# Conv taps ordered by kernel row, evictions first, the channel mix run ahead, and three sets of transfers given to other queues

## The chip, the cores and the metric

The kernel runs on one core of one Trainium2 chip. The metric is device time in microseconds (us): the median of several executions, lower is better. One execution was also recorded by the hardware profiler; stretches and gaps below are read from it.

## The reference

The input x has 16 images of 64 channels and 224 x 224 pixels in float32. Two layers are applied:

```python
x = x + conv3x3(_gn(x)) + bias0                  # masked weights; _gn normalises groups of 2 channels over the whole image
z = _gn(x)
x1, x2 = z[:, :16], z[:, 16:]
x1 = dwconv(x1, w_1xk); x1 = dwconv(x1, w_kx1)   # depthwise, 31 taps along each axis
x = x + gelu(einsum('bchw,oc->bohw', concatenate((x1, x2)), w1) + b1)
```

Both normalisations need sums over a whole image before one pixel of it can be normalised.

## The kernel before, in words

**Tiling.** An image is cut into an upper and a lower half of 112 rows, one on partitions 0 to 63, the other on 64 to 127. A half is worked in 28 chunks (`CH`) of 4 rows. Tile `x1` holds the whole image after layer 0; `xt` holds seven incoming chunks; `zh` and `zl` are rings of four chunks with the normalised image split into a float16 part and a float16 remainder; `gt` (and `xs` for the last image) holds two output chunks; `xs` and `gt` also take the chunks of the next image that are only read for statistics.

**Phases.** `images` runs a phase per step. In `phase(n, mix, conv, stats)` three things go on at once: the mix of image n (1x1 channel matmul, GELU, sum with x, store), the 3x3 convolution of image n+1, and the statistics of image n+2 (`chunk_stats`). The first phase (n = -1) has no mix, phase 14 has no statistics, phase 15 has the mix alone. The phases of images 0 to 13 are a hardware loop. `between(n, ...)` lies ahead of each phase from 0: it closes the statistics of layer 1 (`group`, L864 to L882) and filters 16 channel planes (`SPLIT`) of 112 x 448 elements as matmuls against band matrices (`vertical`, `horizontal`).

**Names that the steps touch.** In a phase, loop j:
- TensorE (PE): `mix_chunk(j+1)` (8 matmuls, L561), then `conv_chunk(j+2)` (108 or more matmuls, L542). A conv waits for the chunk below it in `zh` and `zl` and for the eviction of conv j, which had its two PSUM banks.
- ScalarE (ACT): `norm(j+3)` (L358, L361) writes `zh` and `z32` of chunk j+3. Its ring slot holds chunk j-1, which conv j is the last to read, so it waits for all of conv j. Then `load_d` (L391, in loops 0, 4, 8, 12, 16: four chunks of filtered planes, 448 KB), `restore(j)` (L400: the 16 unfiltered channels of chunk j back into `x1` once the mix has read the filtered ones), `gelu` (L427, L429), half of `store(j-1)`, `save(j-1)` (L384: 16 channels of the convolved image to DRAM), `load_x`, `load_stats`.
- VectorE (DVE): `rest(j+3)` (L770, fills `zl`), `chunk_stats` (L667), `add(j)` (L796: GELU result plus x, needs `restore(j)`), `conv_out(j)` (L804, L807: evicts conv j into `x1`), `x1_stats(j)` (L815).
- SyncE (SP) issues the other half of the loads and stores; in `between` it loads the planes of `zt` (L318) and the statistics chunks, in turn.

Semaphores set the order between engines. Each engine runs its own list in order, so a wait holds back all that is written behind it.

Of the kernel before, what the change touches and what calls it, by code (L numbers as in the profile page):

```python
# [16 lines left out]
def conv_preact_kernel(nc, x, w_co, w_ci, bias0, cmask, imask, k_v, k_h, b_h, b_v, w1t, b1,  # L17
# [35 lines left out]
    with ExitStack() as ctx:  # L53
# [77 lines left out]
        conv_done, evac_done = sem("conv_done"), sem("evac_done")  # L131
# [82 lines left out]
        def store(eng, n, j, h):  # L214
            eng.wait_ge(sum_done, n * CH + j + 2)
            r = HH * h + BL * j
            eng.dma_start(out[n][:, r:r + BL, :], result(n, j)[halves[h]]).then_inc(o_out[j % 4], 16)

# [7 lines left out]
        def _(sp):  # L226
            def load_edge(m, h):
                sp.wait_ge(edge_z32[h], m)
                r = HH - h
                sp.dma_start(xe[halves[h], :], x[m][:, r, :]).then_inc(edge_in[h], 16)  # L230
# [38 lines left out]
            for k in range(SA0 + 2):  # L269
                load_stats(sp, 1, k, both)  # L270
# [12 lines left out]
            def phase(n, mix, conv, stats):  # L283
                m = n + 1
                ahead = SB if mix else SA0
                for j in range(CH):
                    if mix and j:
                        store(sp, n, j - 1, 1)
# [9 lines left out]
                    if stats and j + ahead + 2 < CH:  # L298
                        load_stats(sp, m + 1, j + ahead + 2, (0,))
# [4 lines left out]
                if mix:  # L304
                    store(sp, n, CH - 1, 1)

            def between(n, conv, stats):
# [7 lines left out]
                sp.wait_ge(saved, (n + 1) * 32 * CH)  # L315

                def load_plane(c):
                    sp.dma_start(zt[:, c % 4], s_dram[c:c + 1].rearrange("a (m p) w -> p (a m) w", m=2)  # L318
                                 ).then_inc(zt_in[c % 4], 16)
# [31 lines left out]
        def _(act):  # L351
            def norm(m, c):
                big = m * CH + c
                act.wait_ge(x_in[c % XS], 32 * (XU * m + c // XS + 1))
                act.wait_ge(conv_done, big + 1)
# [47 lines left out]
            def phase(n, mix, conv, stats):  # L403
                m = n + 1

                for j in range(CH):
# [9 lines left out]
                    if mix:  # L416
                        if j % DG == 0 and j // DG + 2 < CH // DG:
                            load_d(j // DG + 2)
                        restore(n, j)
                        if stats and j < 2:  # L420
                            act.wait_ge(stat_used, (m + 1) * CH + SB + 3)
# [521 lines left out]
```

## Time and profile before

| what | us |
|---|---|
| median of 3 runs (4736.9 to 4739.53) | 4738.5 |
| the profiled execution, its own time | 4753.3 |
| its span | 4751.4 |
| PE busy | 3589.9 (76%) |
| DVE busy | 3185.6 (67%) |
| ACT busy | 2156.5 (45%) |
| granted TensorE clock, mean | 0.887 |

Busy times are sums over the span, where all engines work beside each other; none of them fills it. "Granted clock" is the share of full speed that TensorE was given. The stages differ, so the sections below read them apart.

### The profile page before, as it was taken

What the parts mean: (1) busy time and instruction counts of PE and PEld (TensorE: products, weight loads), DVE (VectorE), ACT (ScalarE), POOL (GpSimd) and SP (SyncE); (2) the same over time, 40 slices, a digit from 0 to 9 for tenths busy, and PEclk for the clock granted to TensorE, in tenths of its full rate; (3) what the DMA queues carried; (4) which work ended last, traced back from release to release, by engine and by line L of the source; (5) the groups of instructions that cost most, each with busy time, mean ns of one, the idle gap of its engine ahead of it and who ended that gap; (6) DMA issues with size and microseconds to landing.
All of it is one profiled execution on the core that took longest, in us unless ns stands there. A gap on an engine that the chain in (4) does not pass through costs nothing.

```text
span 4751.4 us, 149686 instructions
## 1 busy us (share of the span) xinstructions
PE 3589.9 (76%) x60162; PEld 2566.6 (54%) x60162; DVE 3185.6 (67%) x4936; ACT 2156.5 (45%) x2845; POOL 30.5 (1%) x36
## 2 busy tenths in 40 slices
PE   2887878688786887868778786887868778687874
PEld 1564555555565565555655555564555655555561
DVE  6767767586675766758577675766757677575662
ACT  1334445444454444545444453544535444454544
POOL 0000000000000000000000000000000000000000
PEclk9998989899898998989889898988989889898985
DMA  8768687786877778687786877868687786876656
GB/s 210 183 154 202 168 209 189 185 209 166 212 181 190 204 181 207 172 205 199 192 205 165 214 188 186 210 169 209 177 201 199 191 204 162 206 195 149 153 141 171
DMA packets 414675, 892.63 MB, mean 188 GB/s; under 512 B 85316, under 2 KB 209348, under 8 KB 410308
## 3 DMA queue, kind: packets, MB, share of 16 engines
q10 hardware_dynamic: 214272, 458.97, 38.3%
q1 hardware_dynamic: 199620, 423.09, 35.9%
q8 instruction: 507, 8.31, 0.7%
q14 instruction: 276, 2.26, 0.2%
HBM read 569.77 MB, written 311.95 MB: 186 GB/s over the span
## 4 chain that ended last, share of the span: by engine, by line
issue 90%; PE 3%; DMA 3%; DVE 1%; ACTq 1%; ACT 1%; SPq 1%; POOL 0%; POOLq 0%; DVEq 0%
PE ps L542 2%; DMA x<-s_x_split 1%; ACTq L400 1%; DMA gt<-in_x 1%; PE ps L630 1%; PE ps L632 0%; DVE gt L796 0%; DVE x L807 0%; SPq L237 0%; DMA zt<-s_x_split 0%; DMA s_dw_out<-dwt 0%; PE ps L561 0%; ACT xs L429 0%; DMA x<-s_dw_out 0%; ACTq L391 0%
## 5 line engine op out<-in xcount | busy, mean ns | idle before, releaser
L542 PE MATMUL ps<-zh,wt 64*64 64x448 f16 (+1 forms) x34560 | 1828.2, 365 | 588.9 <-DVE x L807 533.8
L542 PEld LDWEIGHTS ps<-zh,wt 64*64 64x64 f16 x34560 | 1262.4, 115 | 1290.6 <-issue 998.0
L358 ACT ACTIVATE zh<-xt,v 128x896 f16<-128x896 f32 x448 | 509.1, 1136 | 1740.7 <-PE ps L542 1389.3
L542 PE MATMUL ps<-zl,wt 64*64 64x448 f16 (+1 forms) x17280 | 873.8, 336 | 0.0
L796 DVE SCALAR_TENSOR_TENSOR gt<-gt,v,x 128x896 f32<-128x896 f32 x434 | 496.6, 1145 | 497.5 <-DMA x<-s_x_split 435.9
L770 DVE TENSOR_TENSOR zl<-z,zh 128x896 f16<-128x896 f32 x448 | 486.3, 1086 | 458.5 <-ACT z L361 456.0
L542 PEld LDWEIGHTS ps<-zl,wt 64*64 64x64 f16 x17280 | 610.4, 106 | 176.2
L561 PE MATMUL ps<-x,w1n 64*64 64x448 f32 x3584 | 476.8, 596 | 294.1 <-DMA x<-s_dw_out 149.4
L807 DVE SCALAR_TENSOR_TENSOR x<-ps,v,xt 64x448 f32<-64x448 f32 x896 | 612.4, 683 | 13.4
L429 ACT ACTIVATE gt<-ps,v 64x448 f32<-64x448 f32 x868 | 546.3, 629 | 11.1
L815 DVE BATCH_NORM_STATS2 st<-x 128x6 f32<-128x448 f32 x896 | 516.5, 618 | 15.5
L361 ACT ACTIVATE z<-xt,v 128x896 f32<-128x896 f32 x448 | 501.3, 1119 | 0.0
L667 DVE BATCH_NORM_STATS2 st<-xs 128x6 f32<-128x448 f32 (+1 forms) x692 | 395.0, 615 | 59.9 <-DMA xs<-in_x 59.2
L889 DVE TENSOR_TENSOR dwt<-ps,dbias 112x448 f32<-112x448 f32 x256 | 159.2, 622 | 295.1 <-PE ps L632 155.6
L561 PEld LDWEIGHTS ps<-x,w1n 64*64 64x64 f32 x3584 | 147.5, 142 | 383.9 <-issue 353.2
L453 ACT ACTIVATE zt<-zt,bc 112x448 f32<-112x448 f32 x256 | 191.5, 759 | 298.9 <-DMA zt<-s_x_split 272.1
L804 DVE SCALAR_TENSOR_TENSOR x<-ps,v,xt 128x448 f32<-128x448 f32 x448 | 306.1, 683 | 15.0
L427 ACT ACTIVATE gt<-ps,v 128x448 f32<-128x448 f32 x434 | 269.8, 622 | 81.4 <-PE ps L561 40.6
L630 PE MATMUL ps<-toe,zt 112*112 112x127 f32 x1024 | 236.5, 317 | 91.5 <-ACT pa L459 50.9
L630 PE MATMUL ps<-toe,pa 112*112 112x127 f32 x1024 | 210.5, 288 | 42.0 <-DVE dwt L889 41.0
L630 PEld LDWEIGHTS ps<-toe,zt 112*112 112x112 f32 x1024 | 171.6, 206 | 112.2 <-ACT pa L459 71.1
L632 PE MATMUL ps<-toe,zt 112*112 112x127 f32 x1024 | 224.3, 305 | 0.0
(95 smaller groups left out, 1426.9 us busy)
## 6 DMA issues: line engine op xcount, KB each, us to landing
xs<-in_x SPq DMA_DIRECT2D x478, 224.0 KB, 4.4
xt<-in_x SPq DMA_DIRECT2D x454, 224.0 KB, 3.5
xt<-in_x ACTq DMA_DIRECT2D x442, 224.0 KB, 3.7
out_y<-gt ACTq DMA_DIRECT2D x434, 224.0 KB, 3.5
out_y<-gt SPq DMA_DIRECT2D x434, 224.0 KB, 3.3
s_x_split<-x ACTq DMA_DIRECT2D x896, 56.0 KB, 3.4
zt<-s_x_split SPq DMA_DIRECT2D x256, 196.0 KB, 6.2
s_dw_out<-dwt ACTq DMA_DIRECT2D x256, 196.0 KB, 3.4
```

The lines of the kernel that those rows point to most:

```text
L358: nc.scalar.activation(zh[:, ring(c), 1:W + 1], xt[:, c % XS], ACT.Identity, bias=col(NB1), scale=col(R1)).then_inc(zh_done, 1)
L361: nc.scalar.activation(z32[:, c % 2], xt[:, c % XS], ACT.Identity, bias=col(NB1), scale=col(R1)).then_inc(z32_done, 1)
L429: ins = nc.scalar.activation(flat(g[halves[h], 2:4]), ps[halves[1 - h], b + 1, 0:N], ACT.Gelu, bias=v[halves[h], BU:BU + 1], scale=1.0)
L542: ins = nc.tensor.matmul(ps[tile_of(h, g), conv_bank(c) + g, e * W:(e + rows) * W], wt[halves[h], hl, 3 * ky + kx, :], zz[halves[h], row:r ...
L561: ins = nc.tensor.matmul(ps[tile_of(h, g), mix_bank(n, j) + g, 0:N], w1n[halves[h], :], x1[halves[h], r:r + 2, :], start=True, stop=True)
L630: nc.tensor.matmul(o[:, m * H:m * H + BAND], planes[0][:, m * HH:(m + 1) * HH], band[:, PAD:TW], start=(m == 0), stop=False, skip_group_ch ...
L667: ins = dve_.bn_stats(st1[:, bass.ds(2 * k + r, 1), :].rearrange("p a s -> p (a s)"), chunk[:, 2 * r:2 * r + 2, :])
L770: dve_.tensor_tensor(zl[:, ring(c), 1:W + 1], z32[:, c % 2], zh[:, ring(c), 1:W + 1], ALU.subtract).then_inc(zl_done, 1)
L796: dve_.scalar_tensor_tensor(result(n, j), result(n, j), col(B0), x1[:, BL * j:BL * j + BL, :], ALU.add, ALU.add).then_inc(sum_done, 1)
L804: dve_.scalar_tensor_tensor(flat(x1[:, r:r + 2, :]), ps[:, b, 0:N], col(SOUT), flat(xt[:, j % XS, 0:2, :]), ALU.mult, ALU.add)
L807: ins = dve_.scalar_tensor_tensor(flat(x1[half, r + 2:r + 4, :]), ps[halves[1 - h], b + 1, 0:N], v[half, SOUT:SOUT + 1], flat(xt[half, j % ...
L815: ins = dve_.bn_stats(st2[:, 2 * j + r, :], x1[:, BL * j + 2 * r:BL * j + 2 * r + 2, :])
```

## The change

Four things are edited, and no arithmetic.

1. `conv_chunk` goes through the kernel's rows outermost (`rows`: 0, 1, 2, or 1, 0, 2 in every fourth chunk), with the three products (high, high, low) inside. When the taps of row 0 are done, which alone read chunk c-1, it raises a new semaphore `conv_top`; `norm` and `rest` wait for that and no longer for the whole conv. It starts without the chunk below and waits for that ahead of its last row of taps.
2. In a phase DVE evicts first (`conv_out(j)`, `x1_stats(j)`), then `rest(j+3)`, `add(j+1)`, `chunk_stats`; `add(0)` stands ahead of the loop.
3. The mix runs two chunks further ahead: PE does mixes 0 to 2 first, then conv j+2 and mix j+3 in turn. ACT does the GELU of j+1 at the end of loop j, behind `save`, `load_x` and `load_stats`, with `load_d` and `restore(j+1)` right ahead of it.
4. Both halves of each output store are issued by SP. The planes are loaded by ACT, four ahead and then one behind each `plane_turn`; SP issues the statistics loads of `between` without the planes in turn, and looks one chunk less far ahead.

```diff
@@ store: SP alone
+            def store(n, j):
+                sp.wait_ge(sum_done, n * CH + j + 2)
+                for h, half in enumerate(halves):
+                    r = HH * h + BL * j
+                    sp.dma_start(out[n][:, r:r + BL, :], result(n, j)[half]).then_inc(o_out[j % 4], 16)
...
@@ SP between phases
-                for c in range(4):
-                    load_plane(c)
-                for c in range(SPLIT - 4):
-                    sp.wait_ge(va_done, n * SPLIT + c + 1)
-                    load_plane(c + 4)
-                    if stats and c + 4 < SB + 2:
-                        load_stats(sp, n + 2, c + 4, both)
+                    for k in range(4, SB + 1):
+                        load_stats(sp, n + 2, k, both)
...
@@ ACT
             def norm(m, c):
-                act.wait_ge(conv_done, big + 1)
+                act.wait_ge(conv_top, big + 1)
...
+                if mix:
+                    gelu(0)
                 for j in range(CH):
...
-                    if mix:
-                        if j % DG == 0 and j // DG + 2 < CH // DG:
-                            load_d(j // DG + 2)
-                        restore(n, j)
...
-                        if j:
-                            store(act, n, j - 1, 0)
                     if conv and j:
                         save(m, j - 1)
...
-                    if stats and j + ahead + 2 < CH:
-                        load_stats(act, m + 1, j + ahead + 2, (1,))
+                    if stats and j + ahead + 1 < CH:
+                        load_stats(act, m + 1, j + ahead + 1, (1,))
+                    if mix:
+                        if j % DG == 0 and j // DG + 2 < CH // DG:
+                            load_d(j // DG + 2)
+                        if j + 1 < CH:
+                            gelu(j + 1)
...
             def between(n, conv, stats):
+                act.wait_ge(saved, (n + 1) * 32 * CH)
...
+                for c in range(4):
+                    load_plane(c)
...
                 for c in range(SPLIT):
                     plane_turn(c)
+                    if c + 4 < SPLIT:
+                        load_plane(c + 4)
@@ PE
+                rows = (1, 0, 2) if c % 4 == 0 else (0, 1, 2)
                 late = []
+                for q, ky in enumerate(rows):
+                    if q == 2 and c < CH - 1:
+                        at = turn(tails, NI * CH + ZL0 + 2)
+                        pe.wait_ge(zh_done, big + 2)
+                        wait_turn(zl_done, at, tails, 2 if c == CH - 2 else 1)
+                    for t, (hl, zz, ee) in enumerate(terms):
+                        for kx in range(3):
...
+                    if ky == 0:
+                        ins.then_inc(conv_top, 1)
...
                 if mix:
-                    mix_chunk(n, 0)
+                    for j in range(3):
+                        mix_chunk(n, j)
                 for j in range(CH):
-                    if mix and j + 1 < CH:
-                        mix_chunk(n, j + 1)
                     if conv and j + 2 < CH:
                         conv_chunk(m, j + 2)
+                    if mix and j + 3 < CH:
+                        mix_chunk(n, j + 3)
@@ DVE
+                if mix:
+                    add(0)
                 for j in range(CH):
                     if conv:
+                        conv_out(j)
+                        x1_stats(j)
                         if j + 3 < CH:
                             rest(m, j + 3)
...
+                    if mix and j + 1 < CH:
+                        add(j + 1)
                     if stats and j + ahead < CH:
                         chunk_stats(m + 1, j + ahead)
-                    if mix:
-                        add(j)
-                    if conv:
-                        conv_out(j)
-                        x1_stats(j)
```

On ScalarE in a phase with all three kinds of work, loop 4 before the change, from the norm's edge row to the next norm (a row in brackets waits for the semaphores named; ISA and REGISTER_ALU rows hold a wait or its count):

```order
L391 DMA x<-s_dw_out 16x3584 x2
L395 REGISTER_ALU
L400 DMA x<-s_x_split 16x896 [waits sum_done,mix_done]
L400 DMA x<-s_x_split 16x896
L427 ACTIVATE gt<-ps,v 128x448 [waits o_out2]
L429 ACTIVATE gt<-ps,v 64x448 x2
L217 ISA [waits sum_done]
L217 DMA out_y<-gt 64x896
L381 REGISTER_ALU
L384 DMA s_x_split<-x 16x896 [waits evac_done]
L384 DMA s_x_split<-x 16x896
L223 ISA [waits evac_done]
L223 DMA xt<-in_x 64x896
L209 REGISTER_ALU
L212 ISA [waits stat_used]
L212 DMA xs<-in_x 64x896
```

The same loop on ScalarE now:

```order
L372 DMA s_x_split<-x 16x896 [waits evac_done]
L372 DMA s_x_split<-x 16x896
L218 ISA [waits evac_done]
L218 DMA xt<-in_x 64x896
L209 REGISTER_ALU
L212 ISA [waits stat_used]
L212 DMA xs<-in_x 64x896
L379 DMA x<-s_dw_out 16x3584 x2
L383 REGISTER_ALU
L388 DMA x<-s_x_split 16x896 [waits sum_done,mix_done]
L388 DMA x<-s_x_split 16x896
L403 ACTIVATE gt<-ps,v 128x448 [waits o_out3]
```

The restore and the GELU stood ahead of the statistics load; they now stand behind it and behind its wait for `stat_used`, and the store has gone.

On VectorE, one loop with statistics before the change:

```order
L770 TENSOR_TENSOR zl<-z,zh 128x4x224 [waits z32_done,zh_done,conv_done]
L667 BN_STATS st<-xs 128x6 [waits s_in1]
L667 BN_STATS st<-xs 128x6
L794 REGISTER_ALU
L796 SCALAR_TENSOR_TENSOR gt<-gt,v,x 128x896 [waits r_in1,gelu_done]
L804 SCALAR_TENSOR_TENSOR x<-ps,v,xt 128x448 [waits conv_done,sum_done]
L807 SCALAR_TENSOR_TENSOR x<-ps,v,xt 64x448 x2
L813 REGISTER_ALU
L815 BN_STATS st<-x 128x6 [waits evac_done]
L815 BN_STATS st<-x 128x6
```

One such loop on VectorE now:

```order
L817 SCALAR_TENSOR_TENSOR x<-ps,v,xt 128x448 [waits conv_done,sum_done]
L820 SCALAR_TENSOR_TENSOR x<-ps,v,xt 64x448 x2
L826 REGISTER_ALU
L828 BN_STATS st<-x 128x6 [waits evac_done]
L828 BN_STATS st<-x 128x6
L783 TENSOR_TENSOR zl<-z,zh 128x4x224 [waits z32_done,zh_done,conv_top]
L807 REGISTER_ALU
L809 SCALAR_TENSOR_TENSOR gt<-gt,v,x 128x896 [waits r_in2,gelu_done]
L680 BN_STATS st<-xs 128x6 [waits s_in1]
```

The eviction of a conv no longer stands behind the remainder of the chunk three further on and behind the sum of its own chunk.

On TensorE, the first conv of a phase with mix now, with the mixes ahead of it:

```order
L573 MATMUL ps<-x,w1n 64x448 x4
L532 REGISTER_ALU [waits zh_done]
L496 REGISTER_ALU [waits evac_done,zl_done]
L551 MATMUL ps<-zh,wt 64x448 x24
L551 MATMUL ps<-zl,wt 64x448 x12
L551 MATMUL ps<-zh,wt 64x448 x24
L551 MATMUL ps<-zl,wt 64x448 x12
L496 REGISTER_ALU [waits zl_done,zh_done]
L551 MATMUL ps<-zh,wt 64x448 x24
L551 MATMUL ps<-zl,wt 64x448 x12
L496 REGISTER_ALU [waits gelu_done,d_in0]
L573 MATMUL ps<-x,w1n 64x448 x4
```

The same number of matmuls now stands in three blocks, with a second wait ahead of the third.

## Rows read from the trace of the kernel before

**Rows 1.** Windows: stretch, length, busy time per engine, granted clock, DMA share, GB/s.

```profile
1181.00:1219.00 38.00, 30.95 (x230) 28.72 (x229) 18.24 (x32) 13.96 (x25) 0.00 (x0) 0.91 0.94 246
1238.00:1365.00 127.00, 105.23 (x2000) 70.83 (x2000) 100.97 (x144) 62.77 (x81) 0.00 (x0) 0.92 0.79 208
```

**Rows 2.** Waits of the whole run: total us, times, longest.

```profile
PE ps L542 <- DVE x L807: 533.8, 296, 7.4
DVE gt L796 <- DMA x<-s_x_split: 435.9, 140, 15.3
```

**Rows 3.** Timeline, loop 23 of image 3: start, length, engine, line, in brackets idle time.

```profile
1408.25 1.14 ACT L358 ACTIVATE zh<-xt,v 128x896 f16<-128x896 f32 x1 [2.91 <-PE ps L542]
1409.43 0.78 ACTq L400 DMA_DIRECT2D x<-s_x_split  x2
...
1413.04 1.15 DVE L796 SCALAR_TENSOR_TENSOR gt<-gt,v,x 128x896 f32<-128x896 f32 x1 [1.27 <-DMA x<-s_x_split]
...
1414.22 0.68 DVE L804 SCALAR_TENSOR_TENSOR x<-ps,v,xt 128x448 f32<-128x448 f32 x1
...
1416.54 3.61 PE L542 MATMUL ps<-zh,wt 64*64 64x448 f16 x72 [0.82 <-DVE x L807]
```

**Rows 4.** Timeline, loops 2 and 3 of image 3: a loop in which VectorE never idles.

```profile
1253.97 0.68 DVE L804 SCALAR_TENSOR_TENSOR x<-ps,v,xt 128x448 f32<-128x448 f32 x1
...
1259.21 1.14 DVE L796 SCALAR_TENSOR_TENSOR gt<-gt,v,x 128x896 f32<-128x896 f32 x1
...
1260.38 0.68 DVE L804 SCALAR_TENSOR_TENSOR x<-ps,v,xt 128x448 f32<-128x448 f32 x1
```

**Rows 5.** Timeline, image 14: two conv starts, a mix between, the second without a wait.

```profile
4437.31 3.62 PE L542 MATMUL ps<-zh,wt 64*64 64x448 f16 x84 [1.25 <-DVE x L807]
4442.46 0.94 PE L561 MATMUL ps<-x,w1n 64*64 64x448 f32 x8
4443.21 2.09 PE L542 MATMUL ps<-zh,wt 64*64 64x448 f16 x40
```

**Rows 6.** Timeline, loop 4 of image 3: a restore issued behind a load of planes.

```profile
1262.05 0.78 ACTq L391 DMA_DIRECT2D x<-s_dw_out  x2
1262.99 0.87 ACTq L400 DMA_DIRECT2D x<-s_x_split  x2
...
1269.25 1.15 DVE L796 SCALAR_TENSOR_TENSOR gt<-gt,v,x 128x896 f32<-128x896 f32 x1 [2.76 <-DMA x<-s_x_split]
```

**Rows 7.** Page, DMA issues: count, KB each, median us from issue to landing.

```profile
zt<-s_x_split SPq DMA_DIRECT2D x256, 196.0 KB, 6.2
x<-s_x_split ACTq DMA_DIRECT2D x896, 56.0 KB, 2.8
xs<-in_x ACTq DMA_DIRECT2D x214, 224.0 KB, 4.8
```

**Rows 8.** Timeline, image 3: conv_out 15, end of conv 27, closing group, first plane.

```profile
1355.86 0.68 DVE L804 SCALAR_TENSOR_TENSOR x<-ps,v,xt 128x448 f32<-128x448 f32 x1
...
1440.52 0.26 PE L547 MATMUL ps<-el,wt 64*64 64x224 f16 x1
...
1456.86 0.38 PE L502 MATMUL ps<-mv,gavg 128*128 128x1 f32 x2
...
1471.67 0.62 DVE L889 TENSOR_TENSOR dwt<-ps,dbias 112x448 f32<-112x448 f32 x1 [5.10 <-PE ps L632]
```

**Rows 9.** Timeline, image 4's planes: one load and its use; the last of 16 planes.

```profile
1466.71 0.30 SPq L318 DMA_DIRECT2D zt<-s_x_split  x1
1469.22 0.76 ACT L453 ACTIVATE zt<-zt,bc 112x448 f32<-112x448 f32 x1 [0.27 <-DMA zt<-s_x_split]
...
1506.78 0.62 DVE L889 TENSOR_TENSOR dwt<-ps,dbias 112x448 f32<-112x448 f32 x1 [0.41 <-PE ps L632]
```

**Rows 10.** Timeline, image 14: conv_out 0 and the closing aggregate.

```profile
4385.42 0.68 DVE L804 SCALAR_TENSOR_TENSOR x<-ps,v,xt 128x448 f32<-128x448 f32 x1
...
4596.32 1.67 DVE L864 BATCH_NORM_AGGREGATE mv<-st 128x2 f32<-128x336 f32 x1
```

**Rows 11.** Timeline, image 15 (mix alone): the first and the last of 28 sums.

```profile
4652.26 1.15 DVE L796 SCALAR_TENSOR_TENSOR gt<-gt,v,x 128x896 f32<-128x896 f32 x1 [15.33 <-DMA x<-s_x_split]
...
4746.05 1.15 DVE L796 SCALAR_TENSOR_TENSOR xs<-xs,v,x 128x896 f32<-128x896 f32 x1 [0.59 <-ACT xs L429]
```

More of the change, by code:

```diff
@@ L212, in load_stats @@
                 eng.dma_start(stats_home(m, k)[halves[h]], x[m][:, r:r + BL, :]).then_inc(stats_sem(m, k), 16)
[L214 to L217, printed above, removed]
         def load_x(eng, m, c, hs):
@@ L268, in _ @@
             load_edge(0, 0)
-            for k in range(SA0 + 2):
+            for k in range(SA0 + 1):
                 load_stats(sp, 1, k, both)
@@ L286, in phase @@
                 for j in range(CH):
-                    if mix and j:
-                        store(sp, n, j - 1, 1)
+                    if mix:
+                        store(n, j)
                     if conv:
@@ L404, in phase, with gelu @@
                 m = n + 1
+                def gelu(j):
+                    restore(n, j)
+                    if stats and j < 2:
+                        act.wait_ge(stat_used, (m + 1) * CH + SB + 3)
+                    if last(n) and j >= 2:
+                        act.wait_ge(o_out[j % 4], 1 + 32 * (OU * n + j // 4))
+                    else:
+                        act.wait_ge(o_out[(j + 2) % 4], 1 + 32 * (OU * n + (j - 2) // 4 + 1))
+                    g, b = result(n, j), mix_bank(n, j)
+                    nc.scalar.activation(flat(g[:, 0:2]), ps[:, b, 0:N], ACT.Gelu, bias=col(BU), scale=1.0)
+                    for h in range(2):
+                        ins = nc.scalar.activation(flat(g[halves[h], 2:4]), ps[halves[1 - h], b + 1, 0:N],
+                                                   ACT.Gelu, bias=v[halves[h], BU:BU + 1], scale=1.0)
+                    ins.then_inc(gelu_done, 1)
+                if mix:
+                    gelu(0)
                 for j in range(CH):
@@ L440, in phase @@
                     ahead = SB if mix else SA0
-                    if stats and j + ahead + 2 < CH:
-                        load_stats(act, m + 1, j + ahead + 2, (1,))
-                if mix:
-                    store(act, n, CH - 1, 0)
+                    if stats and j + ahead + 1 < CH:
+                        load_stats(act, m + 1, j + ahead + 1, (1,))
[4 more added lines that the diff above has]
+                            gelu(j + 1)
                 if conv:
@@ L484, in _ @@
         def _(pe):
-            convs, mixes = pe.alloc_register("convs"), pe.alloc_register("mixes")
+            convs, tails, mixes = (pe.alloc_register(name) for name in ("convs", "tails", "mixes"))
             pe.reg_mov(convs, EV0 - 1)
+            pe.reg_mov(tails, ZL0 + 2)
             pe.reg_mov(mixes, 1)
```

62 lines of the change are left out of this document (23 added, 39 removed).

## The prediction

> **What bounds the kernel now.** The windows come first: in 127 us of a phase with mix, conv and statistics PE is busy for 105 and DVE for 101, the clock is at 0.92 and the DMA engines at 0.79 of their time [rows 1]. Nothing is full, so a chain of waits sets the pace. The waits say which: PE's convs wait 533.8 us in 296 places for the eviction L807, and DVE's sums wait 435.9 us for the restored channels [rows 2]. The timeline shows how they hang together [rows 3]: conv 23 ends at about 1408.1, mix 23 runs, only then may the restore go (1409.43), the sum starts at 1413.04 when it has landed, the eviction at 1414.22, and conv 25 at 1416.54. That is 8.4 us from the end of one conv to the start of the one after next, and PE has only conv 24 and a mix to fill it. Three floors lie below. PE: from 4437.31 to 4443.21 a conv and a mix took 5.90 us with no wait [rows 5]. DVE with statistics: 6.41 us per loop with no idle time between 1253.97 and 1260.38 [rows 4]; without statistics it is one pair less (about 1.1 us), 5.3. The loops in fact take more: conv_out 2 to conv_out 15 are 13 loops in 1355.86 - 1253.97 = 101.9 us, 7.84 each [rows 4, 8].
>
> **The change, term by term, for one image of the 14 with all three kinds of work.**
>
> *Order of taps, eviction first.* No matmul is added. The eviction now starts at the end of its conv and is done some 2.1 us later (1414.22 to PE's restart at 1416.54 is 2.3 with the handover), against 5.9 or more of conv and mix on PE. So the chain of rows 3 no longer holds PE, and the remainder for the third row of taps has a whole loop of slack. The new wait ahead of that row is satisfied early; the trace has no wait inside a conv. Its cost is bounded below by nothing and above by the 0.2 that passes between an eviction's end and the first weight load; I take 0.15 per conv, so PE's floor is 6.05.
>
> *Loops 2 to 14, with statistics: where the gain goes.* ScalarE's restore and GELU of j+1 now stand behind the statistics load, and that load waits until DVE has used chunk j+11, the very end of DVE's loop j-1. Call this moment E. From it: the load's issue 0.5, two restore issues 0.8 [rows 3]. The statistics load itself lands a median 4.8 after issue [rows 7], the restore right behind it, so at about E + 0.1 + 4.8 + 0.4 = E + 5.3. DVE meanwhile needs 6.41 - 1.15 - 1.1 = 4.2 us for eviction, image statistics and remainder, then idles 1.1, sums (1.15), does the statistics (1.1): a loop of 7.55. In loops 4, 8 and 12 the 448 KB of planes go ahead of the restore. Before, such a restore was issued at 1262.99 and landed at 1269.25, 6.3 later [rows 6]; now that clock starts at E + 1.45 and about 0.5 is added by the statistics load: E + 8.2, a loop of 10.5. So 10 x 7.55 + 3 x 10.5 = 107.0 against 101.9: **+5.1**. Bounds: a restore with nothing ahead of it takes 2.8 [rows 7], then the plain loop is 6.41 and the other perhaps 9.0, 91 in all (-11); if store, x load and statistics load of SP push every landing out by another 1.2, it is 8.75 and 11.7, 122.6 (+21). I take the middle since the load ahead of the restore has its median from this same crowded stretch.
>
> *Loop 15 to the end of conv 27.* No statistics load is left, ScalarE runs free, and DVE's 5.3 lies under PE's 6.05. Conv 17 starts 2.3 after conv_out 15 starts and takes 5.4; ten more steps of 6.05 and two small groups of the statistics (0.3 each) give 68.8 us. Before: 1440.78 - 1355.86 = 84.9 [rows 8]. **-16.1**, bounds -10 (steps of 6.6) and -18 (5.90). The plane load of loop 16 makes DVE late by some 3.5, but PE needs that eviction only two steps later.
>
> *End of conv 27 to the first plane.* Before 1471.67 - 1440.78 = 30.9: conv 0 of the next image at once, conv 1 only after the late eviction of 27, then the group at 1456.86 and 14.8 more [rows 8]. Now conv_out 27 starts with the conv's end, and the two convs run on end in about 11: 25.8. **-5.1** (-3 to -8).
>
> *Start of a phase.* One more mix (0.94 [rows 5]) is done in the dead time while PE waits for the first GELUs, but the GELU of chunk 1 stands behind a norm: **-1** (-4 to +3).
>
> *Planes.* Before, 15 steps from 1471.67 to 1506.78 take 35.1, 2.34 each [rows 8, 9], the DMA engines at 0.94 [rows 1]. ScalarE now issues the load of plane c+4 behind turn c and meets its norm behind turn c+1, so two steps must hold a landing and about 0.5 of issue and norm: step = (L + 0.5)/2. Alone a plane came in 2.5 (1466.71 to 1469.22 [rows 9]); behind the statistics the median was 6.2 [rows 7]. By this row the first is 1.5 per step and hidden under PE, the second 3.35. On its own queue only a store lies ahead of a plane, so I take L = 4.2, 2.3 per step: **-1**, with -4 and +15 as the ends. The two images without statistics, where nothing crowded the planes before, lose 3 each: **+6** together.
>
> The Trainium skill ("DMA: Bandwidth & Descriptors", section "Queues, rings and completion order") says that each DMA engine takes turns, a packet at a time, between the rows of queues that have work. By that rule a plane no longer stands behind statistics loads issued ahead of it, which is the side I lean to; a restore likewise stands only behind ScalarE's own load. No row here shows two queues apart.
>
> *Sum for 14 images*: 14 x (+5.1 - 16.1 - 5.1 - 1 - 1) = 14 x (-18.1) = -253.
>
> **The other phases.** Image 14 has no statistics and so no wait at E. From conv_out 0 to the aggregate it took 4596.32 - 4385.42 = 210.9 [rows 10]. Now 2.3 until conv 2 starts, 7 for it at the half clock (its start follows idle time), 25 steps of 6.15 and 3.4 for the last eviction and statistics: 166.5. **-44** (-30 to -50). In the first phase PE's step without mix is 5.1 and DVE's 5.3 with statistics, against loops that I read at 6 to 7; long gaps there belong to other transfers and stay: **-13** (0 to -30). In the last phase 27 steps took 93.8 us, 3.47 each [rows 11], because ScalarE waited for each sum to issue its half of the store, ahead of the next restore. Without that four restores can be under way; 0.66 MB per step at the 246 GB/s of rows 1 is 2.7, plus the late plane loads: about 2.85. **-17** (0 to -25). SP's two store issues of 0.5 fit under any of these steps.
>
> **Sum**: -253 + 6 - 44 - 13 - 17 = -321. The profiled execution took 4753.3, so 4432; it lay 14.8 above the median of the runs, so **4417**.
>
> **The rivals.**
>
> *The restores keep up* (chance 0.2). If a restore lands within DVE's 4.2 us, the loops with statistics fall to 6.41 to 7.0. For it: landings of 2.8 [rows 7] and a store less on ScalarE's queue. Against: the same bytes in less time, 208 GB/s x 7.84/6.41 = 254, which is about what the crowded planes stage moved at a share of 0.94 [rows 1]. With 91 us in place of 107 the time is 4417 - 14 x 16 = 4193; with 7.0 and 10, 100 us, it is 4319.
>
> *The transfers get in the way more* (0.17). With the upper bound of 122.6 us the time is 4417 + 14 x 15.6 = 4635. For it: the store, the x load and the statistics load all go out around E. Against: DMA share had 0.2 to spare in that stretch.
>
> *Slower: the planes starve* (0.06). One place, the 16 planes of each image. If a plane loaded by ScalarE needs 7.8, a quarter more than the 6.2 of [rows 7], a step is 4.15 and an image pays 15 x (4.15 - 2.27) = 28 more, 4417 + 395 = 4812. It decides from -321/14 = 22.9 per image, a step of 3.8, a landing of 7.1. For it: the median of 6.2 behind statistics loads, and SP's loads are now free of the planes' pace. Against: 2.5 when alone, and only 9 statistics chunks, some already landed, share the stretch.
>
> *Nothing changes* (0.02). The steps might turn out to be held by the same DMA landings throughout. Against: images without statistics move less and show the same pace.
>
> **How the numbers follow.** The forecast has 0.55, with its own range 4330 to 4520, from about 14 x 6 either way. The remaining 0.45 lies at 4190 to 4330 and 4520 to 4640, and beyond. A range of 4270 to 4590 leaves some 0.2 out. A difference below 0.2% could not be told from none. Slower 0.06, same 0.02, faster 0.92.
>
> **What would show it.** In the changed kernel's profile: PE's wait for the eviction small in loops 16 to 27 and in image 14, where conv starts stand 6.0 to 6.2 apart; in loops 2 to 14 DVE idle ahead of the sum for the restore in every loop, some 1 us, and 4 in every fourth; the waits of norm for PE nearly gone; planes at 2.2 to 2.4 per step; the granted clock up in the second part of a phase. Wrong would make it: PE waiting at the third row of taps, ScalarE too late with a GELU so that a mix holds PE, landings that grow with the load, or loops with statistics at 6.4.

## The result and the profile after

Before 4738.15 us, after **4876.14 us** (medians of 4 runs each; 4868.98 to 4886.62 after): ratio 1.0293, 95% interval [1.0274, 1.0312]. The change makes the kernel 2.9% slower where 4417 was forecast. The profiled execution took 4875.73, its span is 4873.8, and the mean granted clock fell from 0.887 to 0.872.

The waits of the changed kernel for the whole run (engine, line, what released it: total us, times, longest), against [rows 2]:

```profile
DVE gt L809 <- DMA x<-s_x_split: 855.0, 262, 7.6
PE ps L573 <- ACT gt L405: 714.1, 262, 6.8
...
ACT zh L346 <- PE ps L551: 103.8, 56, 7.9
```

PE's wait for the eviction (L820 now), 533.8 us before, is down to 24.9 us in 10 places, as intended. DVE's wait for the restored channels has doubled, from 435.9 in 140 places to 855.0 in 262, and PE's mix (L573) now waits 714.1 us for the GELU of the chunk it reuses the bank of, as often as DVE waits for the restore. DVE is busy for 3140.3 us, no more than before, so a chain through a transfer has replaced a chain through the eviction.

By stage, mean of the 14 images with mix, conv and statistics, from the times of the first plane (`dwt`), of the conv_outs of chunks 0, 2, 15 and 27, and of the closing aggregate:

| us | aggregate to plane 0 | planes 0 to 15 | to conv_out 0 | to conv_out 2 | conv_out 2 to 15 | 15 to 27 | to aggregate |
|---|---|---|---|---|---|---|---|
| before | 19.4 | 35.5 | 19.2 | 15.4 | 102.0 | 90.9 | 5.4 |
| after | 21.5 | 34.7 | 16.8 | 16.8 | 133.7 | 71.9 | 7.0 |

The whole loss is in one column, the 13 loops with a statistics load: +31.7 per image. Everything else together is -17.1.

Windows of the changed kernel, image 3: conv_out 2 to 15, then 15 to 27 (columns as in [rows 1]):

```profile
1282.00:1415.00 133.00, 95.69 (x1666) 63.87 (x1661) 82.86 (x120) 56.59 (x72) 0.00 (x0) 0.85 0.71 171
1415.00:1486.00 71.00, 67.67 (x1404) 50.11 (x1396) 66.41 (x100) 46.54 (x58) 0.55 (x1) 1.00 0.73 199
```

In the first stretch no engine is full and the DMA engines are *less* busy than before (0.71 at 171 GB/s, against 0.79 at 208). In the last one PE works 67.67 of 71 us at a granted clock of 1.00. The two halves of a phase differ in the statistics load and its use, and in the loads of planes (three in the first, one in the second), and run at 10.3 and 6.0 us per loop.

The low share of the first stretch is a mean over bursts. Its 40 slices of 3.3 us, in tenths of the DMA engines' time:

```profile
DMA  9739569944946937919980981974946982791895
```

The timeline of a loop in the first stretch, image 3, answers to [rows 3, 4]; here and below, rows that the reading doesn't need (PE's and its weight loads above all) are left out. Read the last three lines of each loop of DVE (sum L809, statistics L680, eviction L817) with ScalarE's queue (ACTq):

```profile
1331.31 1.14 DVE L680 BATCH_NORM_STATS2 st<-xs 128x6 f32<-128x448 f32 x2
1331.56 1.22 SPq L226 DMA_DIRECT2D out_y<-gt  x2
1332.37 0.67 DVE L817 SCALAR_TENSOR_TENSOR x<-ps,v,xt 128x448 f32<-128x448 f32 x1
1332.62 0.48 ACTq L212 DMA_DIRECT2D xs<-in_x  x1
1333.02 0.52 SPq L218 DMA_DIRECT2D xt<-in_x  x1
1333.25 1.25 ACTq L388 DMA_DIRECT2D x<-s_x_split  x2
1333.78 0.52 SPq L212 DMA_DIRECT2D xs<-in_x  x1
1334.55 0.63 ACT L403 ACTIVATE gt<-ps,v 128x448 f32<-128x448 f32 x1 [5.34 <-issue]
...
1336.70 1.77 PE L573 MATMUL ps<-x,w1n 64*64 64x448 f32 x8 [3.33 <-ACT gt L405]
...
1339.49 1.15 DVE L809 SCALAR_TENSOR_TENSOR gt<-gt,v,x 128x896 f32<-128x896 f32 x1 [2.87 <-DMA x<-s_x_split]
1340.56 1.15 DVE L680 BATCH_NORM_STATS2 st<-xs 128x6 f32<-128x448 f32 x2
1341.62 0.67 DVE L817 SCALAR_TENSOR_TENSOR x<-ps,v,xt 128x448 f32<-128x448 f32 x1
```

The two L680 end at about 1332.5: that is E. ScalarE then issues the statistics load (1332.62) and the restore (1333.25, two DMAs in 1.25), SP puts the store's two halves, an x load and a statistics load out within the same 2.7 us, and the sum starts at 1339.49, E + 7.0. Sum and statistics end 2.2 later, and that is the next E. The ring is E, load, restore, landing, sum, statistics, E: 9.25 us from eviction to eviction. PE only follows. The next loop has the load of planes (L379) in front as well:

```profile
1342.38 1.37 ACTq L379 DMA_DIRECT2D x<-s_dw_out  x2
1343.90 0.88 ACTq L388 DMA_DIRECT2D x<-s_x_split  x2
1352.55 1.15 DVE L809 SCALAR_TENSOR_TENSOR gt<-gt,v,x 128x896 f32<-128x896 f32 x1 [6.69 <-DMA x<-s_x_split]
1354.68 0.67 DVE L817 SCALAR_TENSOR_TENSOR x<-ps,v,xt 128x448 f32<-128x448 f32 x1
```

With E at 1341.7 the sum comes at E + 10.8, and the loop is 13.06 (eviction 1341.62 to 1354.68).

### The profile page after: what moved, and what is told of

Same layout as the page of the kernel before. It is cut to its first block, busy times and chain, and to the rows that moved or that the text cites. A ratio compares the mean times of both kernels' runs of the same rounds, so it can differ in the third digit from the quotient of the medians.

```text
span 4873.8 us, 150729 instructions
## 1 busy us (share of the span) xinstructions
PE 3639.0 (75%) x60162; PEld 2644.4 (54%) x60162; DVE 3140.3 (64%) x4937; ACT 2186.7 (45%) x2845; POOL 17.8 (0%) x36
## 4 chain that ended last, share of the span: by engine, by line
issue 91%; DMA 4%; PE 2%; DVE 1%; ACTq 1%; ACT 1%; SPq 1%; POOL 0%; POOLq 0%; DVEq 0%
DMA x<-s_x_split 2%; PE ps L551 1%; DMA gt<-in_x 1%; PE ps L643 1%; PE ps L645 1%; ACTq L388 0%; PE ps L573 0%; DMA zt<-s_x_split 0%; DVE st L680 0%; SPq L238 0%; DMA x<-s_dw_out 0%; ACT gt L405 0%; POOL v L325 0%; DVE gt L809 0%; ACTq L379 0%
## 5 line engine op out<-in xcount | busy, mean ns | idle before, releaser
L551 PE MATMUL ps<-zh,wt 64*64 64x448 f16 (+1 forms) x34560 | 1979.2, 358 | 84.5 <-issue 51.4
L551 PEld LDWEIGHTS ps<-zh,wt 64*64 64x64 f16 x34560 | 1323.8, 114 | 667.5 <-issue 369.0
L573 PE MATMUL ps<-x,w1n 64*64 64x448 f32 x3584 | 560.7, 697 | 875.6 <-ACT gt L405 714.1
L809 DVE SCALAR_TENSOR_TENSOR gt<-gt,v,x 128x896 f32<-128x896 f32 x434 | 498.6, 1149 | 1090.7 <-DMA x<-s_x_split 855.0
L551 PE MATMUL ps<-zl,wt 64*64 64x448 f16 (+1 forms) x17280 | 1116.4, 348 | 1.5 <-issue 1.5
L551 PEld LDWEIGHTS ps<-zl,wt 64*64 64x64 f16 x17280 | 672.8, 111 | 187.5 <-issue 23.3
L573 PEld LDWEIGHTS ps<-x,w1n 64*64 64x64 f32 x3584 | 136.3, 155 | 1045.3 <-issue 1027.9
L820 DVE SCALAR_TENSOR_TENSOR x<-ps,v,xt 64x448 f32<-64x448 f32 x896 | 611.7, 683 | 13.3
L680 DVE BATCH_NORM_STATS2 st<-xs 128x6 f32<-128x448 f32 (+1 forms) x692 | 394.4, 614 | 42.1 <-DMA xs<-in_x 41.7
L817 DVE SCALAR_TENSOR_TENSOR x<-ps,v,xt 128x448 f32<-128x448 f32 x448 | 301.1, 672 | 11.2 <-PE ps L559 2.4
```

What stands on the lines that cost most here:

```text
L551: ins = nc.tensor.matmul(ps[tile_of(h, g), conv_bank(c) + g, e * W:(e + nr) * W], wt[halves[h], hl, 3 * ky + kx, :], zz[halves[h], row:row ...
L573: ins = nc.tensor.matmul(ps[tile_of(h, g), mix_bank(n, j) + g, 0:N], w1n[halves[h], :], x1[halves[h], r:r + 2, :], start=True, stop=True)
L680: ins = dve_.bn_stats(st1[:, bass.ds(2 * k + r, 1), :].rearrange("p a s -> p (a s)"), chunk[:, 2 * r:2 * r + 2, :])
L809: dve_.scalar_tensor_tensor(result(n, j), result(n, j), col(B0), x1[:, BL * j:BL * j + BL, :], ALU.add, ALU.add).then_inc(sum_done, 1)
L817: dve_.scalar_tensor_tensor(flat(x1[:, r:r + 2, :]), ps[:, b, 0:N], col(SOUT), flat(xt[:, j % XS, 0:2, :]), ALU.mult, ALU.add)
L820: ins = dve_.scalar_tensor_tensor(flat(x1[half, r + 2:r + 4, :]), ps[halves[1 - h], b + 1, 0:N], v[half, SOUT:SOUT + 1], flat(xt[half, j % ...
```

## The experiments

Twelve kernels ran. **Theory A** is the ring above: ScalarE waits for E ahead of the restore, so the restore can't start before E and everything from E to the landing counts in full. **Theory B**: the transfers as such are too many or on the wrong queue, since stores, loads and planes changed places. All ratios are to the kernel before, run beside it; diffs are against the changed kernel, or against e1 where the name says so. e1 to e4, e5 to e8 and e9 to e12 each ran beside the kernel before at another time (its medians: 4738.56, 4743.63, 4759.75), so small differences between these groups are to be read from the ratios. The two stage columns come from one profiled execution each.

| kernel | median us | ratio [95%] | conv_out 2 to 15 | 15 to 27 |
|---|---|---|---|---|
| e1 load behind | 4198.01 | 0.8859 [0.8841, 0.8877] | 88.1 | 72.2 |
| e2 wait ahead, load behind | 4385.77 | 0.9262 [0.9234, 0.9291] | 100.6 | 73.1 |
| e3 load ahead, no wait | 4235.54 | 0.8952 [0.8922, 0.8982] | 91.1 | 72.0 |
| e4 stores shared | 5430.42 | 1.1469 [1.1445, 1.1493] | 136.0 | 90.8 |
| e5 = e1, planes on SP | 4165.84 | 0.8776 [0.8756, 0.8796] | 87.2 | 71.7 |
| e6 = e1, taps undone | 4433.71 | 0.9341 [0.9325, 0.9357] | 95.1 | 79.7 |
| e7 both loads behind | 4165.41 | 0.8787 [0.8770, 0.8804] | 83.1 | 71.1 |
| e8 x load ahead of store | 4777.46 | 1.0069 [1.0043, 1.0095] | 124.7 | 72.9 |
| e9 = e1, mix not ahead | 4770.32 | 1.0022 [0.9996, 1.0047] | 107.5 | 90.8 |
| e10 = e1, eviction last | 5801.45 | 1.2185 [1.2137, 1.2232] | 147.4 | 107.8 |
| e11 = e7 and e5 | 4152.93 | 0.8723 [0.8692, 0.8755] | 84.0 | 70.8 |
| e12 = e1, stores shared behind | 4207.09 | 0.8839 [0.8807, 0.8870] | 86.9 | 72.0 |

**e1: ScalarE's half of the statistics load behind the GELU.**

```diff
-                    if stats and j + ahead + 1 < CH:
-                        load_stats(act, m + 1, j + ahead + 1, (1,))
                     if mix:
 ...
                         if j + 1 < CH:
                             gelu(j + 1)
+                    if stats and j + ahead + 1 < CH:
+                        load_stats(act, m + 1, j + ahead + 1, (1,))
```

> The changed kernel with ScalarE's statistics load put behind the GELU of chunk j+1, so neither that load nor its wait for the used statistics chunk stands ahead of the restore. Theory A (the loop with statistics is a ring: end of VectorE's statistics, ScalarE's load, restore, landing, sum, statistics): the ring is open, conv_out 2 to 15 falls from 134 us to about 100 (7.7 per loop), the time from 4876 to about 4400. Theory B (the landings are slow because all loads and stores of a loop go out together, whoever waits): the sums still wait some 3 us for the restore, 125 to 134 us, the time stays above 4750. Theory C (the new wait inside the conv, or the mix run ahead, holds PE and so everything): no change either, 4876 within 1%.

4198.01, 678 us under the changed kernel, from two lines that change places. Of these, 14 x (133.7 - 88.1) = 638 are in the column of the ring. About 4400 was expected for an open ring, so the gain is two fifths larger than said. e1's timeline, image 3, same rows as above:

```profile
1152.08 0.67 DVE L817 SCALAR_TENSOR_TENSOR x<-ps,v,xt 128x448 f32<-128x448 f32 x1
...
1155.76 1.03 ACTq L388 DMA_DIRECT2D x<-s_x_split  x2
1156.24 1.15 DVE L809 SCALAR_TENSOR_TENSOR gt<-gt,v,x 128x896 f32<-128x896 f32 x1
1157.30 1.15 DVE L680 BATCH_NORM_STATS2 st<-xs 128x6 f32<-128x448 f32 x2
1158.36 0.67 DVE L817 SCALAR_TENSOR_TENSOR x<-ps,v,xt 128x448 f32<-128x448 f32 x1
...
1162.52 1.15 DVE L809 SCALAR_TENSOR_TENSOR gt<-gt,v,x 128x896 f32<-128x896 f32 x1
```

A restore (1155.76) now goes out ahead of the sum and statistics of the chunk before it. Its own sum is the one at 1162.52, 6.8 us later. That is no less than the 6.2 of the changed kernel, but here the time isn't on a ring: DVE doesn't idle, and the loop is 6.28 (1152.08 to 1158.36). In this stretch of image 3 only the loops with planes still wait for the restore and take 8.0 to 9.6; over the run DVE's wait for it is 183.5 us in 114 places. e1's window over conv_out 2 to 15, and the slices of the same stretch:

```profile
1122.00:1212.00 90.00, 82.95 (x1670) 59.07 (x1665) 81.98 (x119) 54.30 (x68) 0.00 (x0) 0.98 0.96 253
```

```profile
DMA  9988898999799899899999889999998899999789
```

The same transfers now pass in 90 us, with the DMA engines at 0.96 and 253 GB/s. Theory B has no room left in this column, since all bytes and queues are those of the changed kernel, and neither has Theory C of the expectation, since PE's order is the same too.

**e2 and e3: is it the wait or the bytes?** e2 keeps ScalarE's wait for E ahead of the restore and moves only the DMA; e3 keeps the DMA ahead, but of the chunk one earlier, whose buffer was freed a whole loop before, so that its wait is over when ScalarE comes to it. (The first of these chunks, half of which SP no longer loads, makes two more lines of e3's edit.)

```diff
 e2:
-                        load_stats(act, m + 1, j + ahead + 1, (1,))
+                        wait_stats(act, m + 1, j + ahead + 1)
 ...
+                        load_stats(act, m + 1, j + ahead + 1, (1,))
 e3:
-                    if stats and j + ahead + 1 < CH:
-                        load_stats(act, m + 1, j + ahead + 1, (1,))
+                    if stats and j + ahead < CH:
+                        load_stats(act, m + 1, j + ahead, (1,))
```

> As the run before, but the wait for the used statistics chunk stays where it is, ahead of the restore; only the load itself goes behind the GELU. It parts the wait from the 224 KB ahead of the restore in ScalarE's queue. Theory A, the wait is what counts: the ring stays, shorter by the load's issue (0.6) and by its share of the landing (about 1), 10.3 to about 8.8 per loop, the time about 4876 - 14 x 13 x 1.5 = 4600. Theory A with the bytes as the main part: near the run before, 4400 to 4450. Theory B: above 4750.

> The changed kernel with ScalarE's half of the statistics load taken for a chunk one earlier (j+12 in place of j+13), still ahead of the restore: the same bytes ahead, but its wait is for a chunk used a whole loop before and so is over when ScalarE gets there. Theory A, the wait counts: as good as with the load behind the GELU, about 4400 to 4480. Theory A with the bytes as the main part: 4600 to 4800. Theory B: above 4750.

Over e1, the bytes alone cost 38 us (e3), the wait alone 188 (e2), both 678. Both runs are below every branch of their expectations (4400 and up). The parts don't add up: 224 KB ahead of the restore cost little while the restore has a loop to land, and the wait costs little where nothing stands between it and the restore. Where the planes do, it costs: in image 3 the three loops of e2 with a load of planes take 10.6 to 12.2 (8.0 to 9.6 in e1), the other ten 6.3 to 7.7. The timeline of e2, image 3, shows the short form of the ring:

```profile
1209.22 1.14 DVE L685 BATCH_NORM_STATS2 st<-xs 128x6 f32<-128x448 f32 x2
...
1210.53 0.78 ACTq L391 DMA_DIRECT2D x<-s_x_split  x2
...
1214.44 1.15 DVE L814 SCALAR_TENSOR_TENSOR gt<-gt,v,x 128x896 f32<-128x896 f32 x1
```

E is 1210.4, the restore goes out at once, and the sum follows at E + 4.1, without idle time of DVE ahead of it. With the load in front it is E + 7.0. Of the difference, 0.6 is the load's own issue; from the restore's issue to the sum it is 3.9 here and 6.2 there, so in this pair the landing is slower by at least 2.3. Over all loops of image 3 without planes it is 3.9 to 5.3 in e2 and 5.6 to 6.6 in the changed kernel.

**e8: how much of that is the other queue?** The ring stays whole; SP issues its x load (224 KB), which waits for an eviction, ahead of the store, which waits for the sum, in place of right behind it.

```diff
-                    if mix:
-                        store(n, j)
                     if conv:
 ...
+                    if mix:
+                        store(n, j)
```

> The changed kernel (4876 us), its ring left whole, with SyncE's load of x ahead of its store of chunk j instead of behind it. That load is free some 4 us earlier, so 224 KB leave the burst that goes out with the restore, on the other queue. If the restore is slow because of all that is under way at once, its landing comes 1 us sooner and each loop of the 13 with statistics shortens by as much: about 4700. If only what stands ahead of it in ScalarE's own queue counts: 4876 within 0.5%.

124.7 in place of 133.7, 0.7 us per loop, over half of the expected gain. In e8 the x load goes out behind the restore and no longer ahead of it. Bytes on SP's queue do delay the restore on ScalarE's. The median time from issue to landing of one restore DMA, in the stretch from conv_out 2 to 15 of image 3, before, in the changed kernel and in e8:

```profile
x<-s_x_split ACTq DMA_DIRECT2D x26, 56.0 KB, 3.1
x<-s_x_split ACTq DMA_DIRECT2D x28, 56.0 KB, 5.2
x<-s_x_split ACTq DMA_DIRECT2D x28, 56.0 KB, 4.6
```

The Trainium skill ("DMA: Bandwidth & Descriptors", section "Queues, rings and completion order") says that each DMA engine takes turns between the rows of queues that have work. The 0.7 agrees; a restore that stood behind its own queue alone would not have moved.

**e4: the store's upper half back on ScalarE**, ahead of the statistics load, as a test of what the stores' queue is worth.

```diff
+                    if mix:
+                        act.wait_ge(sum_done, n * CH + j + 2)
+                        act.dma_start(out[n][:, BL * j:BL * j + BL, :], result(n, j)[halves[0]]
+                                      ).then_inc(o_out[j % 4], 16)
                     ahead = SB if mix else SA0
```

> The changed kernel with the upper half of each output store issued by ScalarE again, ahead of its statistics load; all else as changed. It tests whether two stores in a row on SP's queue, right ahead of its two loads, are what delays everything around the restore. Theory A: the ring stays, the restore now has 224 KB more ahead of it in its own queue, 4876 to 4950, and in the last phase ScalarE waits for sums again (+10 to 20). Theory D, the stores on SP are the cost: below 4800.

5430.42 where 4876 to 4950 was expected: a miss. ScalarE now waits for *sum* j ahead of restore j+1, and sum j itself waits for restore j. That closes the same ring without any statistics, in every loop of a phase:

```profile
1562.92 1.15 DVE L812 SCALAR_TENSOR_TENSOR gt<-gt,v,x 128x896 f32<-128x896 f32 x1 [0.91 <-DMA x<-s_x_split]
1564.23 0.55 ACTq L428 DMA_DIRECT2D out_y<-gt  x1
1564.88 1.87 ACTq L387 DMA_DIRECT2D x<-s_x_split  x2
...
1569.99 1.15 DVE L812 SCALAR_TENSOR_TENSOR gt<-gt,v,x 128x896 f32<-128x896 f32 x1 [1.55 <-DMA x<-s_x_split]
```

Sum, store at its end, restore, sum: 7.07 us. It shows most where the ring through E was absent: conv_out 15 to 27 takes 90.8 in place of 71.9, and the 27 steps from the first to the last sum of the last phase, which has neither conv nor statistics, take 170.5 in place of 73.5. conv_out 2 to 15, which had its ring already, rises only from 133.7 to 136.0. I had taken the store for a load on the queue, and it was a wait. **e12** puts the same half store on ScalarE behind the GELU, on e1:

> The same base (4198 us), with the upper half of each store issued by ScalarE behind the GELU of j+1, where the sum of chunk j has long been made and nothing of the ring waits for it. It tests the stores' queue without the wait ahead of the restore that made the earlier run with shared stores 5430. If that run was slow because of the wait and the bytes ahead of the restore, this one lies within 1.5% of 4198. If stores on ScalarE's queue as such cost: above 4350.

4207.09 against e1's 4198.01, ratios 0.8839 [0.8807, 0.8870] and 0.8859 [0.8841, 0.8877]: no difference between the queues can be told for the stores.

**e7 and e5, e11: what else stands ahead.** e7 moves the load of planes behind the GELU too; e5 gives the planes between phases back to SP; e11 does both.

```diff
                     if mix:
-                        if j % DG == 0 and j // DG + 2 < CH // DG:
-                            load_d(j // DG + 2)
                         if j + 1 < CH:
                             gelu(j + 1)
+                        if j % DG == 0 and j // DG + 2 < CH // DG:
+                            load_d(j // DG + 2)
```

> The same base (4198 us), with the 448 KB plane load of every fourth loop behind the GELU too, so that nothing stands ahead of the restore. The loops with it take 8.0 to 9.6 against 6.28 of the others; if the restore's place in the queue is the cause they fall to 6.3 to 6.8: 3 or 4 loops of 2.3 per image, about 4198 - 14 x 8 = 4090. If the mix then waits for its planes instead, no gain: 4200 or more.

> The version with the statistics load behind the GELU (4198 us), with the planes loaded from SyncE's queue again, in turn with the statistics chunks as before. The planes stage took 34 to 36 us per image in both kernels, so if the queue does not matter there: 4180 to 4230. If its own queue helps as the prediction had it (steps of 2.3 and not more): up to 4250. If loading from ScalarE costs (its loads wait behind each turn): 4100 to 4170, and 1 to 3 us less for the two images without statistics.

> The two edits that each gave 32 us on the same base (plane load of every fourth loop behind the GELU: 4165; planes of the stage between loaded from SyncE's queue: 4166), together. If they add up: 4130. If both gave the same transfers room: 4160.

e7 (4165 where 4090 was expected) brings conv_out 2 to 15 to 83.1, 6.39 per loop, which is DVE's 6.41 of [rows 4]; but conv_out 0 to 2 rises from 13.7 to 16.4 and takes half of it back. A new wait says what is next in its profile (ScalarE's GELU for the landing of the store whose buffer it reuses):

```profile
ACT gt L403 <- DMA out_y<-gt: 344.5, 169, 4.6
```

It was 166.5 in e1. e11 has the lowest median, **4152.93**, 12.8% under the kernel before, but the upper end of its ratio's interval (0.8755) lies just under the lower ends of e5's and e7's (0.8756, 0.8770), so the lead is small, and the 4130 that adding up would give is missed. Planes from SP are worth 32 us by the medians (e5 against e1), and the intervals of the ratios are apart; but its planes take 34.4 against 34.7, no one column holds the gain, and its cause is not shown.

**e6, e9, e10: are the three parts of the reordering worth having?** Each takes one back, on e1, and leaves the rest as changed. So e9 keeps ScalarE's GELU of j+1 in loop j, and in e10 the eviction of j stands behind the sum of j+1, not behind that of j as in the kernel before: neither is the old order in full.

```diff
 e6 (and the taps by term again, upto in place of the later waits):
-                act.wait_ge(conv_top, big + 1)
+                act.wait_ge(conv_done, big + 1)
 ...
-                dve.wait_ge(conv_top, big + 1)
+                dve.wait_ge(conv_done, big + 1)
 e9:
-                    for j in range(3):
-                        mix_chunk(n, j)
+                    mix_chunk(n, 0)
                 for j in range(CH):
+                    if mix and j + 1 < CH:
+                        mix_chunk(n, j + 1)
 ...
 e10:
-                        conv_out(j)
-                        x1_stats(j)
 ...
+                    if stats and j + ahead < CH:
+                        chunk_stats(m + 1, j + ahead)
                     if mix and j + 1 < CH:
                         add(j + 1)
-                    if stats and j + ahead < CH:
-                        chunk_stats(m + 1, j + ahead)
+                    if conv:
+                        conv_out(j)
+                        x1_stats(j)
```

> The same base (4198 us), with the old order of taps: one block per product, all waits ahead of the conv, and norm and rest again wait for the whole conv. If the gain comes from the eviction and the mix ahead, the norm has 4.3 us of eviction, statistics and remainder to hide behind and the time stays at 4200 to 4250. If the early release of the ring slot carries it: above 4350. If the wait inside the conv costs 0.15 or more per conv: below 4198 by up to 60.

> Base: the version with the statistics load behind the GELU (4198 us). The mix goes back to one chunk ahead (mix 0, then mix j+1 and conv j+2 in turn); ScalarE's and VectorE's order stay as changed. Mix j+1 then starts only when conv j+1 has ended, and the restore and GELU of j+1, which ScalarE has in loop j, wait for it; behind them stands norm j+4. If the mix ahead is what lets the restore go early: 4450 or more. If it is of little use: 4200 to 4260.

> The same base (4198 us), with VectorE's loop in the old order of its parts (remainder, statistics, sum of j+1, then eviction and image statistics). The restore has less of VectorE's work ahead of its sum (2.2 us in place of 4.2) and the eviction waits for the sum. If eviction first is what frees PE: 4400 to 4600. If the other edits already did: within 1% of 4198.

All three matter, two far more than I expected. Waits of e6, e9 and e10, one fence each:

```profile
ACT zh L346 <- PE ps L546: 656.4, 330, 11.0
```

e6 (+236 over e1): the norm waits for the whole conv and stands ahead of the restore on ScalarE, so the taps by row don't only free the buffer early, they let the restore go: DVE's wait for it is 382.8 us here and 183.5 in e1.

```profile
ACT gt L403 <- PE ps L573: 794.6, 218, 14.3
...
DVE gt L808 <- DMA x<-s_x_split: 625.4, 284, 5.5
PE ps L551 <- DVE x L819: 577.4, 295, 8.4
```

e9 (+572): with mix one chunk ahead the GELU waits for PE, and PE's wait for the eviction is back at 577.4, where it was 533.8 [rows 2]. Its 15 to 27 takes 90.8, the 90.9 of before. So the old chain is back when the mix doesn't run ahead, and the other edits with it then give nothing that can be told (0.9996 to 1.0047). How they would do with the GELU back in its old place was not tried.

```profile
DVE gt L809 <- DMA x<-s_x_split: 1616.8, 380, 8.7
PE ps L551 <- DVE x L820: 1162.5, 398, 10.5
```

e10 (+1603): a third ring. Its timeline, image 4:

```profile
1511.34 0.68 DVE L817 SCALAR_TENSOR_TENSOR x<-ps,v,xt 128x448 f32<-128x448 f32 x1
...
1513.44 0.81 ACTq L372 DMA_DIRECT2D s_x_split<-x  x2
...
1515.07 1.75 ACTq L388 DMA_DIRECT2D x<-s_x_split  x2
...
1521.03 1.15 DVE L809 SCALAR_TENSOR_TENSOR gt<-gt,v,x 128x896 f32<-128x896 f32 x1 [4.38 <-DMA x<-s_x_split]
1522.10 0.68 DVE L817 SCALAR_TENSOR_TENSOR x<-ps,v,xt 128x448 f32<-128x448 f32 x1
```

The save of chunk j waits for its eviction and stands ahead of a restore, and with the old order the next eviction stands behind that restore's sum: 10.8 us a turn. PE's wait for the eviction is 1162.5 us here, so the eviction has to stand first too; mix ahead alone doesn't break the old chain.

## Why the prediction was wrong

**The step that failed** is the term "Loops 2 to 14, with statistics: where the gain goes". The mechanism is the one it names, E, load, restore, landing, sum. The size is not: it has the sum at E + 5.3 and E + 8.2, and the loops at 7.55 and 10.5, 107.0 us in all with 122.6 as the bound. Measured were E + 7.0 and E + 10.8, loops of 9.25 and 13.06, and **133.7** in the mean, outside the bound. 14 x (133.7 - 107.0) = 374 us. The prediction built the restore's landing from the median 4.8 of the statistics load in the kernel before, and 0.4 behind it. There a restore DMA landed 3.1 after its issue in this stretch, and here 5.2 (the fence under e8). Here the sum releases the store and, 1 us on, E releases both statistics loads, so every restore of these loops goes out beside the store, the x load and SP's statistics load, 896 KB on the other queue. The prediction had also read the turn-taking between queues to mean that a restore stands only behind ScalarE's own load, and e8 shows that it doesn't. The rival "The transfers get in the way more" named this and was priced too low: it added 1.2 per landing, and 1.7 and 2.6 were due. The spare DMA share that I held against it says nothing of a burst: the share was 0.71 in the very stretch of the slow landings, with slices at 0.9 beside slices at 0.4 and less.

**The rival that the restores keep up** is what e1 and e7 came to: its 6.41 per loop and 254 GB/s against 6.28 in e1's plain loops and 253 GB/s in its window. What it needed was not a shorter landing but a restore issued off the ring.

**The slower rival was in the wrong place.** It had the planes starve. They took 34.7 for 15 steps, -0.8 with -1 predicted. (The prediction's own formula, (4.2 + 0.5)/2, gives 2.35 per step and so no change; the -1 goes with the 2.27 that it uses further on. That is 14 us in all and decides nothing.) The slower case was the ring, which I had seen and given no price beyond 4635.

**Loop 15 to the first plane** came out 5.8 longer than said: 68.8 + 25.8 = 94.6 was predicted, 71.9 + 7.0 + 21.5 = 100.4 measured, against 115.7 before in the mean (90.9 + 5.4 + 19.4) and 115.8 in the rows I started from. 3.1 of it is in the loops, still inside their bound, and 2.7 in the joint, where I had the two convs run on end: PE pauses 3.48 us ahead of conv 1 of the next image and starts it at half the clock. PE, changed kernel, image 3, conv 1 and the closing group, and the window over the start of conv 1:

```profile
1493.76 2.46 PE L551 MATMUL ps<-zh,wt 64*64 64x448 f16 x24 [3.48 <-issue]
...
1500.38 0.38 PE L503 MATMUL ps<-mv,gavg 128*128 128x1 f32 x2
```

```profile
1493.50:1496.50 3.00, 2.74 (x32) 1.64 (x36) 0.81 (x2) 0.00 (x0) 0.00 (x0) 0.50 0.98 252
```

The kernel before had such a pause too (3.14 us), which the prediction put down to the late eviction of 27 alone:

```profile
1449.93 4.34 PE L542 MATMUL ps<-zh,wt 64*64 64x448 f16 x52 [3.14 <-issue]
```

That eviction ended at 1448.14, 1.8 us ahead of conv 1. 14 x 5.8 = 81 us.

**Right, by the same table**: the wait for the eviction is gone, the loops without statistics run at 6.0 (6.05 predicted per step), and the planes are as said. Start of a phase -1.0 (predicted -1). Image 14 took 167.7 from conv_out 0 to the aggregate (166.5 predicted, 210.9 before), from these rows:

```profile
4574.33 0.68 DVE L817 SCALAR_TENSOR_TENSOR x<-ps,v,xt 128x448 f32<-128x448 f32 x1
...
4741.99 1.67 DVE L878 BATCH_NORM_AGGREGATE mv<-st 128x2 f32<-128x336 f32 x1
```

The first aggregate came 13 us earlier (predicted -13), and the last image's sums took 73.5 in place of 93.8 (-20.3; predicted -17):

```profile
4795.35 1.15 DVE L809 SCALAR_TENSOR_TENSOR gt<-gt,v,x 128x896 f32<-128x896 f32 x1 [13.14 <-ACT gt L405]
...
4868.80 1.15 DVE L809 SCALAR_TENSOR_TENSOR xs<-xs,v,x 128x896 f32<-128x896 f32 x1 [2.29 <-DMA x<-s_x_split]
```

The two images without statistics lose nothing in their planes (24.5 before and after; +6 was predicted). The sum: 4432 + 374 + 81 - 6 = 4881, against a profiled execution of 4875.7.

**Open**: of the 2.3 us or more by which the landing is slower than in e2's short ring, e8 gives 0.7 to SP's x load. How the rest divides between the own queue's 224 KB, the store and SP's statistics load was not tried. e3's trace bears on it: there the same 224 KB stand ahead of the restore on its queue, but not all is released at once, and the time from issue to landing in image 3's stretch has a median of 4.1 for one restore DMA, against 5.2 in the changed kernel. So the load ahead on the own queue doesn't explain the 5.2 alone. Nor is it known what the pause of 3.5 us ahead of conv 1 is; no row names a releaser.

## What to carry to other kernels

Before a wait is put ahead of a transfer on an issuing engine, follow what is waited for back: if it needs that very transfer one turn earlier, a ring is closed, and each thing between the wait and the landing is paid in full on every turn, be it a load that cost 38 us off the ring (e3) or a store whose own wait closes one more ring (e4, 554 us over the changed kernel). Issue what others wait for first, and what only fills buffers last (e1, e7). And price a landing on a ring from transfers that are released together, not from a median over ones that are not; a low mean of the DMA share is no spare capacity where all of them go out at once.

## What the runs showed of the hardware

Two restore DMAs, 0.78 us to issue in [rows 3], took 1.25 in the changed kernel's ring, right behind the statistics load, 1.75 in e10, behind the x load, and 1.87 in e4, right behind the store; why is not shown. A restore of 112 KB that was issued with nothing right ahead of it on its queue had its sum 3.9 later (e2), with 224 KB ahead of it and SP's burst beside it 6.2 (1333.25 to 1339.49), while the mean DMA share was 0.71. In e1 (image 3, conv_out 2 to 15) the same bytes flowed at 253 GB/s and a share of 0.96, with DVE idle for the restore only in the loops with planes: the pace came from how early each transfer was released, not from how much there was to move.
